# Two layers of a graph network on one core: the third, fifth and seventh gather of a step wait for TensorE

## The edit

From the third iteration on, three more waits stand inside a step's eight gathers, each followed by an increment of a semaphore that nothing waits for. The third gather of step n waits until the sums of step n-3 are placed, the fifth until the look-up of TensorE's step n-1 is made, the seventh until the rows of step n-2 are summed. The second iteration leaves the loop and is written out without these waits.

```diff
+PACED_FROM = 2
@@
+        gathers_paced = sem("gathers_paced")
@@
-            def gather_group(indexed, step, s, chunks, rows):
+            def gather_group(indexed, step, s, chunks, rows, behind_sums=False):

                 pool.wait_ge(indexed, step + 1)

                 pool.sem_inc(gathers_begun, 1)
                 for j in range(chunks):
+                    if behind_sums and j == 2:
+                        pool.wait_ge(group_summed, step - 2 + FREE)
+                        pool.sem_inc(gathers_paced, 1)
+                    elif behind_sums and j == 4:
+                        pool.wait_ge(coefs_ready, step + U * OFF)
+                        pool.sem_inc(gathers_paced, 1)
+                    elif behind_sums and j == 6:
+                        pool.wait_ge(rows_read, step - 1 + FREE)
+                        pool.sem_inc(gathers_paced, 1)
                     pool.indirect_dma_start(gathered_rows[:, s, j, 0:D], None, rows,
                                             bass.IndirectOffsetOnAxis(ap=idx[:, s, j:j + 1], axis=0)
                                             ).then_inc(rows_gathered[s], 16)
@@
-                with pool.Fori(1, GATHERED) as i:
+                for step in range(U, PACED_FROM * U):
+                    gather_group(idx_ready, step, step % U, CH, x[:, :])
+                with pool.Fori(PACED_FROM, GATHERED) as i:
                     for s in range(U):
-                        gather_group(idx_ready, i * U + s, s, CH, x[:, :])
+                        gather_group(idx_ready, i * U + s, s, CH, x[:, :], True)
```

## The computation

```python
# layer 0
coeff = w_comp[etype]                          # (E, 4)
msg_b = einsum('ei,bio->ebo', h[src], weight)
msg = einsum('ebo,eb->eo', msg_b, coeff) * edge_weight[:, None]
x = layernorm(x + relu(segment_sum(msg, dst) + bias))
# layer 1, with a self loop of weight 1 for each node
norm = deg_inv[dst] * ew
out = segment_sum(norm[:, None] * (x @ W)[src], dst) + b
x = layernorm(x + out)
```

## The kernel as it stood

| what | value |
|---|---|
| median of the runs | 2019.48 us |
| the profiled execution, its own time | 2025.19 us |
| its span in the trace | 2023.3 us |
| TensorE matmul busy | 1650.3 us (82%) |
| GpSimd busy | 1432.0 us (71%) |
| VectorE busy | 1376.8 us (68%) |
| ScalarE busy | 985.3 us (49%) |
| gathers (L819): busy, idle before them | 1412.1 us, 516.1 us, of which 441.9 us is issue |
| row sums (L1270) held up by gathers that had not landed | 102.3 us, 27 times |
| chain that ended last: TensorE, GpSimd gathers, landing gathers | 45%, 19%, 4% |
| mean granted TensorE clock | 0.925 |

### One profiled run, no edit

One profiled execution on the slowest core, in us unless ns is written; L12 is line 12 of the kernel. 1 busy time (PEld: TensorE's weight loads), 2 busy tenths in 40 slices (PEclk: granted clock), 3 DMA queues, 4 the chain that ended last, 5 costly groups with the idle time before them and its releaser, 6 DMA issues.

```text
span 2023.3 us, 65359 instructions
## 1 busy us (share of the span) xinstructions
PE 1650.3 (82%) x24156; PEld 1279.2 (63%) x24156; DVE 1376.8 (68%) x3752; ACT 985.3 (49%) x2453; POOL 1432.0 (71%) x1522
## 2 busy tenths in 40 slices
PE   3599998767777877778788888889899988889876
PEld 2467667555555665656566666767677766777744
DVE  6755667766686676766686866767686567667446
ACT  4354565645464455555445555545545445445103
POOL 6577677777777777777777777777777767766640
PEclk7799999978799988889898999999999999999987
DMA  7121213444455544455554455554555444554694
GB/s 160 32 43 36 42 36 96 147 137 143 143 165 157 160 128 121 122 173 149 145 151 115 120 145 150 161 157 121 144 153 167 143 121 115 140 150 128 204 363 149
DMA packets 192668, 274.77 MB, mean 136 GB/s; under 512 B 66386, under 2 KB 137475, under 8 KB 186471
## 3 DMA queue, kind: packets, MB, share of 16 engines
q1 hardware_dynamic: 100928, 156.26, 23.2%
q0 software_dynamic: 47936, 49.18, 13.2%
q10 hardware_dynamic: 43495, 65.20, 10.4%
HBM read 173.51 MB, written 97.00 MB: 134 GB/s over the span
## 4 chain that ended last, share of the span: by engine, by line
PE 45%; POOL 19%; issue 12%; DVE 7%; DMA 5%; ACT 5%; ACTq 4%; SPq 2%; DVEq 1%; POOLq 0%
POOL gathered_rows L819 19%; PE coefs_ps L1342 6%; PE node_ps L1250 5%; PE dense_ps L1250 4%; PE coefs_ps L1376 4%; PE types_ps L1250 4%; ACT room L1047 4%; PE sums_ps L1250 4%; DMA gathered_rows<-in_x,idx 4%; PE coefs_ps L1330 3%; PE sums_ps L1282 3%; PE sums_ps L1270 2%; DVE first_room L1874 2%; ACTq L676 2%; PE node_ps L1260 2%
## 5 line engine op out<-in xcount | busy, mean ns | idle before, releaser
L819 POOL DMA_INDIRECT gathered_rows<-in_x,idx x1491 | 1412.1, 947 | 516.1 <-issue 441.9
L1874 DVE TENSOR_TENSOR first_room<-first_room,dve_ps 128x1024 bf16<-128x1024 bf16 x693 | 433.1, 681 | 0.9
L1047 ACT COPY room<-dense_ps 128x294 f32 x462 | 200.3, 434 | 332.4 <-PE dense_ps L1250 253.8
L1923 DVE TENSOR_TENSOR dve_ps<-coefs_ps,edges 128x32 f32<-128x32 f32 (+1 forms) x187 | 36.9, 198 | 413.4 <-PE coefs_ps L1234 407.9
L1250 PE MATMUL dense_ps<-first_room 128*128 128x245 bf16 (+1 forms) x1386 | 243.3, 285 | 46.7 <-DVE first_room L1874 46.6
L1047 ACT COPY room<-node_ps 128x294 f32 x462 | 200.3, 433 | 158.8 <-PE dense_ps L1250 39.4
L1250 PE MATMUL sums_ps<-first_room 128*128 128x245 bf16 (+2 forms) x1386 | 257.7, 295 | 0.0
L1868 DVE TENSOR_TENSOR first_room<-dve_ps,first_room 128x1960 bf16<-128x1960 f16 (+4 forms) x272 | 251.6, 946 | 0.0
L1250 PE MATMUL types_ps<-first_room 128*128 128x245 bf16 (+1 forms) x1386 | 249.3, 291 | 0.0
L1047 ACT COPY room<-sums_ps 128x294 f32 x462 | 203.5, 440 | 82.0 <-ACT room L1047 49.0
L1250 PE MATMUL node_ps<-first_room 128*128 128x245 bf16 (+1 forms) x1386 | 242.9, 284 | 0.0
(11 more groups left out here) (307 smaller groups left out, 2596.9 us busy)
## 6 DMA issues: line engine op xcount, KB each, us to landing
acc_room<-block_table ACTq DMA_DIRECT2D x115, 374.5 KB
gathered_rows<-in_x,idx POOLq DMA_INDIRECT x1491
type_rows<-in_edge_type SPq DMA_DIRECT2D x248, 96.0 KB
block_table<-room SPq DMA_DIRECT2D x12, 1872.5 KB
block_table<-room SPq DMA_DIRECT2D x13, 1498.0 KB
block_table<-room SPq DMA_DIRECT2D x8, 2247.0 KB
acc_room<-block_table ACTq DMA_DIRECT2D x45, 321.0 KB
block_table<-room SPq DMA_DIRECT2D x11, 1123.5 KB
```

The costliest lines, as they stand in the source:

```text
L819: pool.indirect_dma_start(gathered_rows[:, s, j, 0:D], None, rows, bass.IndirectOffsetOnAxis(ap=idx[:, s, j:j + 1], axis=0)).then_inc(rows ...
L1047: nc.scalar.copy(blocks_out[:, q % 2, :, bass.ds(offset, nodes)], dense_ps[j % 4][:, 0:nodes * TILES].rearrange("p (w h) -> p h w", h=TILE ...
L1874: last = nc.vector.tensor_tensor(lo_hot[:, w, q0:q1, :, :], lo_hot[:, 2, q0:q1, :, :], part_of_weights(w), ALU.mult)
```

## Forecast, written ahead of the run

The prediction took GpSimd as the bound from about 300 to 1600 us and TensorE before 320 and after 1600 us. It summed 2019.5 + 4.5 (late entry) + 2 (either end) = 2026 us, range 2015 to 2048 us.

## On the chip

Change in run time: +0.39%.

The changed kernel takes 2026.74 us (median of 24 runs, 2023.31 to 2034.71), against 2018.94 us for the kernel before (24 runs, 2014.42 to 2025.5). The ratio is 1.0039, with a 95% interval of 1.0031 to 1.0047: it is slower by 7.9 us, between 6.3 and 9.5.

What follows compares the result with a forecast made beforehand.

Steps and rivals of the forecast that it cites:

- GpSimd bounds the stretch from 300 to 1600 us, and a delay there carries to the end: From about 300 to 1600 us GpSimd, a step every 10 us, is the bound; its late entry carries to the end.
- In the middle the waits never bite: In the GpSimd-bound middle, indices are some 10 us old, so the three waits hide in 0.30 us of issue.
- The waits might cost GpSimd's sequencer 0.1 us each, nearly 40 us in all: Over 130 bound steps, waits costing 0.1 us each of sequencer time would add nearly 40 us; the upper end covers part.
- GpSimd enters its bound stage late by 4 to 5 us: At the bound stage's start, delay from the fifth gather's old start to the look-up's end; 4.5 us in the sum.
- 1 to 3 us for gathers that land late at either end: At either end, short TensorE steps meet gathers landing later, adding 1 to 3 us; 2 us in the sum.
- TensorE is seldom held after 1600 us: Before 320 and after 1600 us, TensorE is seldom held by gathers, so most of the delay there is free.
- The strongest way to be faster, free DMA engines for block loads: Before 320 and after 1600 us, held-back gathers free DMA for block loads: 2010 us; faster by over 0.2% given 0.15.
- early term: GpSimd's late entry into its bound stage, 4 to 5 us, put into the sum as 4.5 us.
- other term: Short TensorE steps at either end meeting later-landing gathers, 1 to 3 us, put into the sum as 2 us.
- time of the kernel before: The whole kernel's time without the change, taken as 2019.5 us at the start of the sum.

## Looking back

### Why the prediction was right

The forecast was 2026 us (2015 to 2048), 6.5 us slower; 2026.74 us was measured, 7.9 us slower (6.3 to 9.5).

The main cause: the new waits, nearly always the fifth gather's for the look-up, hold GpSimd back where it is about to become the bound, at two places, and TensorE loses the time at both. GpSimd enters the long stage in which it puts out gathers with no pause (from about 330 us) 3.4 us later behind TensorE's steps than before; with the waits in the steps up to about 360 us alone the kernel was 3.6 us slower (1.6 to 5.7). At the last steps, where TensorE again waits for gathers, the row sums come 2.6 us later in every trace with late waits, and from there to the end takes as long as ever (86.3 to 87.2 us). The time of the kernel with waits from about 1600 us on alone, 0.6 us slower (1.8 us faster to 3.0 us slower), agrees with 2.6 us but does not show it. Together 6.0 us, of a measured 7.9 us (6.3 to 9.5).

- *GpSimd bounds the stretch from 300 to 1600 us, and a delay there carries to the end.* Right in what it says of the delay; the stretch is shorter. Four stalls between 490 and 955 us, 14.7 us in all, in a kernel without the waits, made it 12.7 us slower (9.1 to 16.4). But TensorE's row sums wait for gathers only from 374 us to about 1433 us in the trace of before; from there to 1600 us GpSimd runs without a pause and nothing waits for it.
- *In the middle the waits never bite.* Right. With the waits in that part alone the ratio was 0.9996 (0.9982 to 1.0009), and no pause of GpSimd was over 0.3 us. The reason was read rightly too: from step 33 to step 156 the indices are 7 to 18 us old before when their gathers start, and the fifth gather's wait needs them younger than about 3 us.
- *The waits might cost GpSimd's sequencer 0.1 us each, nearly 40 us in all.* They did not: 640 gathers of the middle took 799.97 us before and 800.08 us after.
- *GpSimd enters its bound stage late by 4 to 5 us.* The mechanism was right, the size a little high: 3.4 us. The sum took the whole distance from the fifth gather's old start to the look-up's end. But the kernel before makes a pause of its own at that place, for the indices of the next step (1.04 us in the timeline, 0.74 us of it more than issue), and after the change that pause is gone, so part of the delay replaces an old one. The fifth gather itself is 4.1 us later, which is what the forecast had reckoned.
- *1 to 3 us for gathers that land late at either end.* In size right, in place half: TensorE's row sums wait for no gather before 330 us in any trace, so the early end gives none; the late end gives 2.6 us (GpSimd is 3.4 us later there, but the last gathers land sooner behind their records, 4.5 us against 5.3). There the statement that TensorE is seldom held after 1600 us was true of all steps but the last ones, and those are the ones that count: step 185's row sums wait 4.27 us before and 6.01 us after.
- *The strongest way to be faster, free DMA engines for block loads.* Not seen. Outside the bound stage DMA is busy as before, 0.20 of the engines from 100 to 300 us and 0.49 from 1600 to 1900 us in both traces.

That the forecast lies within 1 us of the measured time is partly luck: its early term was 1.1 us too high, its other term 0.6 us too low, its time of the kernel before 0.6 us too high, and 1.9 us was not in it at all.

The two delays that the traces show leave that 1.9 us of the 7.9 us without a cause. The interval's lower end, 6.3 us, leaves 0.3 us. Whether there is a third, small loss was not found out: single executions of one kernel differ by more than that.

A gather's record ends long before its rows are there, so a pause-free stream alone does not tell when TensorE can go on. In the trace of after the eighth gather of step 185 is recorded until 1929.1 us and the row sums that need it start at 1933.58 us, 4.5 us later. The Trainium skill, in "Perfetto Trace Analysis", section "DMA Instruction — SWDGE (GPSIMD)", says that the profiler's end of such a DMA is the last descriptor written, not the data moved. This trace agrees that the record does not end with the data; what it does end with, no run here shows.

### What to carry to other kernels

An engine that issues transfers at a fixed rate and will be the bound later needs its lead kept: before holding it back "for free" in a stretch where it waits anyway, look at the last steps before it becomes the bound, since here the lead lost there was not made up while the engine was the bound, and the time lost with it came back nowhere. Where a bound engine's waits move but their total stays (516.1 and 514.1 us of idle time here), totals say nothing: measure the distance from an event that the change cannot touch to the first and the last step of the bound stage. A wait whose count was always there cost nothing that could be measured here, so the age of the awaited event, not the number of waits, is what to estimate.

### What was not expected of the hardware

Semaphore waits and increments between indirect gathers left no clear mark: with three more of each per step, and counts computed from the loop's register, 640 gathers took 800.08, 800.58 and 800.80 us in the three traces with waits in the middle, and 799.68 to 800.51 us in the four with neither waits nor stalls there. So the 1.25 us from gather to gather changed by less than 0.002 us. And the delays repeat closely: across eight traces, whose executions lie up to 14.6 us apart, the distance at the entry takes two values, 167.5 us without early waits and 170.9 us with them, each within 0.1 us.
